# A four-layer graph network on one core: where TensorE turns the preceding tile's features in layers 1 and 2

## The edit

In layers 1 and 2 `turn` of the preceding tile is called inside `aggregate`, behind the first two groups of sums and ahead of the loop over the others. `node_products` of that tile stays behind all sums. The last tile's `turn`, behind the loop over the tiles, is as it was, and so is layer 3 (it passes None). The other engines' code is not edited.

```diff
-            def aggregate(l, t, lm, lg):
+            def aggregate(l, t, lm, lg, turned):
 ...
                 for i in range(2):
                     c = lo_t + i * J
                     four(t, c, i, lm + w_t + c, lg + gb_t + c)
+                if turned is not None:
+                    turn(turned, t - 1)
                 with pe.Fori(lo_t + 2 * J, last_t + J, J) as c:
                     four(t, c, 0, lm + w_t + c, lg + gb_t + c)
 ...
                 for t in range(NT):
-                    aggregate(l, t, lm, lg)
+                    e = l * NT + (t + NT - 1)
+                    aggregate(l, t, lm, lg, e if t > 0 else None)
                     if t > 0:
-                        e = l * NT + (t + NT - 1)
-                        turn(e, t - 1)
                         node_products(e, t - 1, l + 1, e if t == 1 else e - 1)
 ...
             for t in range(NT):
-                aggregate(L - 1, t, lm, lg)
+                aggregate(L - 1, t, lm, lg, None)
```

## The computation

```python
x = layernorm(x + x @ W0)                 # W0: 256 x 256, scattered from the first edges
X = x
for l in range(4):
    h   = einsum('ni,rio->rno', X, W[l])              # messages: each node's features by four matrices
    msg = h[etype, src] * inv_deg[:, None]            # gathered by edge
    agg = segment_sum(msg, dst, num_segments=3125)    # summed by destination
    out = agg + X @ root[l] + bias[l]
    out = elu(layernorm(out) * gamma[l] + beta[l])
    X   = out + X
return layernorm(x + X)
```

## Where the time went without the edit

| | |
|---|---|
| median of three runs | 2535.83 us |
| the profiled execution, its span | 2537.18 us, 2535.5 us |
| PE busy, share of the span | 2014.7 us, 79% |
| POOL busy | 1550.7 us, 61% |
| DVE busy | 1362.6 us, 54% |
| ACT busy | 221.8 us, 9% |
| mean granted TensorE clock | 0.84 of 2.4 GHz |

### One profiled run, no edit

How to read it: one execution, slowest core, us unless ns; L and a number is a source line. 1 busy time by engine, 2 the same in 40 slices (tenths; PEclk the granted TensorE clock), 3 DMA queues, 4 the chain that set the end, 5 groups by cost and what they waited for, 6 DMA issues and landing times.

```text
span 2535.5 us, 40779 instructions
## 1 busy us (share of the span) xinstructions
PE 2014.7 (79%) x6490; PEld 1176.6 (46%) x6491; DVE 1362.6 (54%) x4785; ACT 221.8 (9%) x448; POOL 1550.7 (61%) x1632
## 2 busy tenths in 40 slices
PE   3477757777777778898889979888899698877775
PEld 2244434344444433445556633455566334455554
DVE  6675574445555542345566623345666324556677
ACT  2102200000011110000111100001111000000000
POOL 4200077777775207777777567777777377777772
PEclk8589959899999996678999965789999856777787
DMA  5002243344443223344444333344445333334341
GB/s 155 0 16 93 92 145 105 104 129 123 138 129 104 72 92 106 104 122 129 130 145 148 115 98 105 113 130 131 138 148 152 125 105 105 104 105 120 104 121 56
DMA packets 106090, 282.48 MB, mean 111 GB/s; under 512 B 30450, under 2 KB 41824, under 8 KB 105620
## 3 DMA queue, kind: packets, MB, share of 16 engines
q0 software_dynamic: 75264, 205.62, 28.4%
q10 hardware_dynamic: 19550, 62.97, 6.5%
q1 hardware_dynamic: 11110, 12.02, 1.6%
HBM read 221.13 MB, written 59.38 MB: 111 GB/s over the span
## 4 chain that ended last, share of the span: by engine, by line
PE 52%; issue 13%; POOL 10%; DVE 10%; DMA 8%; DVEq 2%; ACT 2%; POOLq 1%; ACTq 0%; SPq 0%
PE acc L555 26%; POOL ring L372 10%; PE hp L501 8%; DMA ring<-h_rows,idx 7%; PE pw L501 7%; PE acc L544 4%; PE acc L547 3%; PE rowb L564 1%; DVE S L1093 1%; DVE S L1042 1%; ACT XT L641 1%; POOLq L216 1%; PE tr L490 1%; PE acc L522 1%; DVE rsv L994 1%
## 5 line engine op out<-in xcount | busy, mean ns | idle before, releaser
L372 POOL DMA_INDIRECT ring<-h_rows,idx x1568 | 1503.9, 959 | 888.1 <-issue 819.8
L555 PE MATMUL acc<-ring,S 128*128 x3936 | 1242.6, 457 | 144.1 <-SPq L279 109.5
L555 PEld LDWEIGHTS acc<-ring,S 128*128 128x128 f32 x3936 | 781.3, 218 | 585.7 <-issue 499.0
L1106 DVE TENSOR_SCALAR S<-iota,ecol 128x128 f32<-128x128 f32 x1476 | 486.6, 367 | 665.6 <-PE acc L555 583.3
L1093 DVE SCALAR_TENSOR_TENSOR S<-iota,ecol,rowb 128x128 f32<-128x128 f32 x492 | 152.8, 346 | 201.2 <-PE acc L555 148.6
L501 PE MATMUL hp<-held,XT 128*128 128x512 f32 (+1 forms) x416 | 205.3, 639 | 29.4 <-ACT XT L641 29.4
L501 PE MATMUL pw<-held,XT 128*128 128x512 f32 (+1 forms) x384 | 192.1, 647 | 25.9 <-ACT XT L641 25.9
L544 PE MATMUL acc<-held,XT 128*128 128x256 f32 (+1 forms) x400 | 121.5, 432 | 57.9 <-issue 57.9
L723 ACT ACTIVATE work<-work 128x256 f32<-128x256 f32 x100 | 41.7, 417 | 1299.0 <-DVE work L1135 1293.4
L564 PE MATMUL rowb<-inv_sel,held 128*128 128x512 bf16 x123 | 48.5, 394 | 116.6 <-DVE S L1093 63.4
L1042 DVE TENSOR_TENSOR S<-iota,work 128x400 bf16<-128x400 f32 x196 | 108.6, 625 | 60.1 <-PE acc L522 60.1
(11 more groups left out here) (250 smaller groups left out, 918.3 us busy)
## 6 DMA issues: line engine op xcount, KB each, us to landing
h_rows<-hst ACTq DMA_DIRECT2D x100, 512.0 KB, 2.9
ring<-h_rows,idx POOLq DMA_INDIRECT x1568, 2.8
x_rows<-X ACTq DMA_DIRECT2D x1, 3200.0 KB, 10.0
held<-x_rows ACTq DMA_DIRECT2D x1, 3200.0 KB, 11.9
X<-x SPq DMA_DIRECT2D x1, 3072.0 KB
held<-weights SPq DMA_DIRECT2D x16, 128.0 KB, 4.0
held<-weights SPq DMA_DIRECT2D x4, 512.0 KB, 5.2
out<-X ACTq DMA_DIRECT2D x2, 1024.0 KB
```

Of the source, the lines that this page charges most:

```text
L372: pool.indirect_dma_start(ring[:, k, :], None, h_gather, bass.IndirectOffsetOnAxis(ap=idx[:, g * J + j:g * J + j + 1], axis=0)).then_inc(l ...
L555: nc.tensor.matmul(accs[t % 2][:, 0:D], S[:, at * J + j, :], ring[:, bass.ds((c + j) % SLOTS, 1), :].rearrange("p a d -> p (a d)"), start= ...
L1106: v.tensor_scalar(S[:, at * J + j, :], iota[:, t * P:(t + 1) * P], dst_c[:, bass.ds(c + j, 1)], inv_c[:, bass.ds(c + j, 1)], ALU.is_equal, ...
```

## Forecast, written ahead of the run

Gathers bound layers 1 and 2, TensorE their tails. 0.95 us at tile 18 plus 6 x 0.57 us gives 4.4 us a layer, 8.8 us together: 2535.83 to 2527.0 us; range 2523.0 to 2530.5, eight in ten 2521.5 to 2535.0.

## Measured

The edit saved 0.54% of the run time.

The changed kernel takes 2523.99 us in the median of seven runs (2520.5 to 2529.72), against 2535.83 us before (seven runs, 2533.55 to 2540.32). The ratio is 0.9946, with a 95% interval of 0.9931 to 0.9960: 0.5% faster, 11.8 us by the medians, 13.7 us by the ratio. The forecast was 2527.0 us, 8.8 us less.

The account below looks back on a forecast made before the run.

Parts of the forecast that it names:

- What bounds: Layers 1 and 2: gathers set some 492 us each; TensorE paces the tail after tile 18, and only that can shrink.
- The wait on the copy: Tile ends, layers 1 and 2: messages stop waiting for ScalarE's copy of the transposed features, 0.57 us a tile.
- the price of the pair: Two transposes amid TensorE's sums: taken as 0.38 us, bounds 0.25 and 0.95 us; tiles 19 to 24 take 10.75 us.
- its spread: Forecast's own range, 2523.0 to 2530.5 us; the last messages' clock may fall either way, 3.0 us a layer.
- The wait on the features: TensorE's wait on `xn_ready` before the moved pair: met 1.5 us ahead, so the pair does not wait.
- VectorE did not become the bound: First rival: VectorE's round becomes 11.06 us, a tile gains 0.26 us, 5.0 us in all: 2530.8 us; chance 0.12.
- the gap of 0.33 us: VectorE, tile 20: least gap between features and the third group's S; if a floor, VectorE's round is 11.06 us.
- Landings did not bind behind tile 18: Second rival, given back: pair costly amid sums or landings bind in tiles 19 to 24; 2534 to 2536 us; chance 0.11.
- 2 us of room at tile 19's landing: Tile 19's last column lands at 1393.5 us, its last sum starts near 1395.8 us, 0.57 us earlier after the change.
- the third rival: TensorE's clock falls as tiles 15 to 24 begin, 8.9 us more per half-clock tile; two tiles 2544.8 us; chance 0.06.
- The tail's end: End of layer 1: tile 24's features, last transposes, messages, store and next gather all move by the same 4.37 us.

Follow-up runs that it names:

- the late six tiles: The changed kernel with the early transposition in tiles 19 to 24 of layers 1 and 2 alone; 2527.34 us, ratio 0.9957 to the kernel before.
- the first fourteen: The changed kernel with the early transposition in tiles 1 to 14 of layers 1 and 2 alone; 2538.25 us, ratio 1.0002 to the kernel before.
- doubling: The changed kernel with the pair of transposes issued twice behind the second group of sums; 2526.40 us in a single run.
- The run behind the first group: The changed kernel with the transposition behind the first group of sums instead of the second; 2548.88 us, ratio 1.0053 to the kernel before.

## Afterwards

### Why the prediction was right, and where its size was off

**What bounds.** Right. Gathers set the length of layers 1 and 2 up to tile 18, TensorE the tail. The two runs that split the tiles show it: the late six tiles keep about 10 of 12 us, the first fourteen give nothing. One reading under it was not as sure as it looked: ahead of tile 18's last sums the profile of before names VectorE's matrices for a wait of 0.16 us (1382.89 us), not a landing. In the changed kernel tile 18 waits for landings (0.50 us at 1386.62 us).

**The wait on the copy and the price of the pair.** The step that the messages stop waiting was right (no such wait is left between 1386 and 1451 us). The price of the pair was the mis-sized term: "I take the pair's own busy time, 0.38 us", with 0.25 us as the lower end. It is 0.22 us, below that end, in the changed kernel and by doubling. The messages gave another 0.07 us: from their start to the root product 1390.59 - 1387.15 = 3.44 us instead of 1389.29 - 1385.78 = 3.51 us, now that they follow the sums without a pause. So the shortest round is 0.80 us shorter, not 0.57. Some take up to 10.65 us, for a reason that the profile doesn't name: the six rounds from the messages behind tile 18 to those behind tile 24 take 1450.52 - 1387.15 = 63.37 us where they took 1453.70 - 1385.78 = 67.92 us, and the same in layer 2. That is 4.55 us a layer, 0.76 us a round, where the forecast had 3.42 us. Two layers make 2.3 us more, and 8.8 + 2.3 = 11.1 us, beside 11.8 us of the medians.

The profiles' 13.3 us hold some 2 us that the change is not shown to have made. The last messages of layer 2, took 5.37 us at a granted clock of 0.68 instead of 6.71 us at 0.54, which brought the layer's end 1.35 us nearer; the forecast had left this to its spread. In layer 1 tile 18's last landing came 0.7 us sooner, counted from the first gather.

By the Trainium skill, "TensorE: Matmul & The Clock Gate", Part 4, some 275 ns for a 128x128 bf16 transposition in one kernel, the gain would have been an estimated 6.7 us. One float32 transposition here lasts 273 ns, close to the page's figure, but a pair between matmuls costs 0.22 us: duration is not price, and the measurement decides.

**The wait on the features.** Met in time, but with 0.48 us to spare instead of 1.5. The prediction took VectorE's phase from the old round: a shorter round of TensorE alone brings the features later within it. The run behind the first group shows what lies beyond that margin.

**The rivals.** VectorE did not become the bound: the gap of 0.33 us was a wait for sums, not a floor; in tile 20 no wait is left there now, and VectorE still waits 1.97 us for sums later in that round. Landings did not bind behind tile 18: TensorE's only wait for one from 1386 to 1451 us is that tile's 0.50 us. The prediction's 2 us of room at tile 19's landing left out the 0.95 us that it had itself taken off tile 18; by its own figures some 0.8 us is left, and still no wait shows. The clock did not fall in the last tiles, but it did briefly ahead of them. The stretches of the earlier trace rows in the changed kernel, with one more between them (us, busy of PE, PEld, DVE, ACT, POOL, clock, DMA share, GB/s):

```profile
944.00:1100.00 156.00, 134.09 (x262) 60.22 (x261) 49.74 (x146) 1.45 (x4) 115.53 (x122) 0.61 0.36 103
1300.00:1340.00 40.00, 36.38 (x131) 23.36 (x130) 23.23 (x77) 5.05 (x11) 30.44 (x32) 0.96 0.48 144
1386.00:1453.00 67.00, 66.50 (x249) 44.78 (x249) 47.52 (x171) 12.48 (x25) 41.34 (x43) 1.00 0.44 134
```

From 1300 to 1340 us the kernel before had 1.00. Here TensorE had waited for three landings in tile 13 (0.61, 0.44 and 0.69 us), and its next messages took 5.07 us instead of 3.60, at a granted clock of 0.70, a mix of 1.2 and 2.4 GHz:

```profile
1326.46 5.07 PE L501 MATMUL hp<-held,XT 128*128 x8
```

It cost nothing, since tile 15 still had to wait 0.59 us for a landing. So the third rival's mechanism is there, in one place, and did not reach the tail.

**The tail's end.** Right: the last transposition still waits for the features of tile 24 (2.05 us) and moved with the messages of tile 23.

### What to carry to other kernels

In a phase fed by a stream, find the last place where the stream binds; only what is shortened behind it changes the time, and there each round counts in full. A small step whose result another engine must carry on goes into the middle of its engine's work, as early as its own input is surely there; one group too early cost more than the whole gain here. Then look for the same wait in the neighbouring phases, and move the helper engine's step along with it: in layer 0 the transposition's place alone was worth too little to tell from nothing (2.5 us by the medians), with the copy's place some 26 us.

### What the runs showed of the hardware that was not expected

Two 128x128 float32 transposes between float32 matmuls, each 0.27 us long in the trace, added 0.22 us to TensorE's order, as much as one matmul of a sum (0.22 us); a second pair behind the first added another 0.22 us.
